# Four instead of two buffers for the one-hot matrices of a graph kernel's last sum

## What was changed

The two f32 tensors `ohf` and `scaled` have the same shape (two buffers of a group each). In the last stage the one-hots of groups 0 and 1 of a half now go to `ohf` and those of groups 2 and 3 to `scaled`, whose earlier users have finished by then. VectorE waits for the group four back instead of two back. The third layer's sums keep `ohf` alone.

```diff
+        def hotf(q):
+
+            return (ohf, scaled)[q // 2][:, q % 2, :, :]
+
...
                         for q in range(GPH):
-                            n, p = 2 * GPH * i + GPH * h + q, q % 2
+                            n = 2 * GPH * i + GPH * h + q
                             if q == 0:
                                 dve.wait_ge(sem(f"msg_loaded{h}"), 16 * i + 16)
-                            if not (first and h == 0 and q < 2):
-                                dve.wait_ge(sem("acc3"), n - 1)
-                            nc.vector.tensor_tensor(ohf[:, p, :, :], iota[:, :].unsqueeze(1).to_broadcast([P, GT, P]),
+                            if not (first and h == 0):
+                                dve.wait_ge(sem("acc3"), n - 3)
+                            nc.vector.tensor_tensor(hotf(q), iota[:, :].unsqueeze(1).to_broadcast([P, GT, P]),
                                                     ring[:, h, q * GT:q * GT + GT, D:MW].to_broadcast([P, GT, P]),
                                                     ALU.is_equal).then_inc(sem("weighted3"), 1)
...
                     for t in range(GT):
-                        last = pe.matmul(PS[:, bass.ds(blocks[t] * D, D)], ohf[:, q % 2, t, :], ring[:, h, q * GT + t, 0:D],
+                        last = pe.matmul(PS[:, bass.ds(blocks[t] * D, D)], (ohf[:, q % 2, t, :] if L == 2 else hotf(q)[:, t, :]), ring[:, h, q * GT + t, 0:D],
                                          start=False, stop=True, skip_group_check=True)
                     last.then_inc(sem(f"acc{L}"), 1)
```

## The program it belongs to

```python
def _L3_gnn_ref(all_emb, edge_index, edge_type, weight):
    head, tail = (edge_index[0], edge_index[1])
    edge_relation_emb = weight[edge_type]
    neigh_relation_emb = all_emb[tail] * edge_relation_emb
    res_emb = jax.ops.segment_sum(neigh_relation_emb, head, num_segments=all_emb.shape[0])
    return res_emb
...
x = _layernorm(x + _L3_gnn_ref(x, edge_index, edge_type_24, L3_gnn_weight), axis=-1)
```

## Baseline

| what | before |
|---|---|
| timed runs, us | 7004.22, 7005.23, 7005.53 (median 7005.23) |
| span of the profiled execution (its time on the chip by the trace), us | 6993.8 |
| busy over the span | TensorE 3427.8 (49%), VectorE 3226.7 (46%), ScalarE 1340.9 (19%), GpSimd 4547.2 (65%) |
| stretch 6600 to 6950 us: matmuls L1570, busy | 57.30, 76.83, 76.39 in each 100 us, then 40.13 in 50 us |
| one-hots of the last stage, L1036 | 208, 691 ns each, 141.6 us together |
| matmuls of the last stage, L1570 | 1664 records, 314 ns each by the record |
| mean granted clock of TensorE, 6700 to 6900 us | 0.88 and 0.91 of full speed |

### One profiled run, no edit

One profiled execution on the slowest core, in us unless ns is written; L12 is line 12 of the kernel. 1 busy time (PEld: TensorE's weight loads), 2 busy tenths in 40 slices (PEclk: granted clock), 3 DMA queues, 4 the chain that ended last, 5 costly groups with the idle time before them and its releaser, 6 DMA issues. The chain is left out here.

```text
span 6993.8 us, 108716 instructions
## 1 busy us (share of the span) xinstructions
PE 3427.8 (49%) x33505; PEld 2686.3 (38%) x33640; DVE 3226.7 (46%) x6523; ACT 1340.9 (19%) x3067; POOL 4547.2 (65%) x4437
## 2 busy tenths in 40 slices
PE   0222222599999767754444444233333344444376
PEld 0222221355555466643344333222222333333365
DVE  6100000477777788885666666232344422222244
ACT  0000000122222145533444332000000122222100
POOL 4677777677777445537777772777777477777600
PEclk9999999555555555555555556666656677777788
DMA  5222221344444434423322323222211222222265
GB/s 100 83 81 80 84 79 56 115 129 131 129 125 132 111 123 138 138 78 75 76 74 74 74 74 92 61 52 52 51 48 48 51 74 76 73 74 77 74 161 138
DMA packets 343925, 622.99 MB, mean 89 GB/s; under 512 B 78949, under 2 KB 234503, under 8 KB 323760
## 3 DMA queue, kind: packets, MB, share of 16 engines
q1 hardware_dynamic: 198076, 331.89, 15.0%
q0 software_dynamic: 135616, 233.91, 14.6%
q10 hardware_dynamic: 10164, 56.28, 2.0%
HBM read 398.59 MB, written 225.12 MB: 89 GB/s over the span
## 5 line engine op out<-in xcount | busy, mean ns | idle before, releaser
L462 POOL DMA_INDIRECT ring<-node_rows,idx_ring x1664 | 1693.7, 1018 | 624.7 <-issue 521.5
L462 POOL DMA_INDIRECT ring<-rel_rows,idx_ring x832 | 818.2, 983 | 382.4 <-issue 381.2
L488 POOL DMA_INDIRECT messages<-ring,idx_ring x832 | 826.3, 993 | 326.7 <-issue 325.7
L1570 PE MATMUL PS<-ring,ohf 128*128 128x128 f32 x3328 | 598.9, 346 | 877.0 <-DMA ring<-rel_rows,idx_ring 699.7
L445 POOL DMA_INDIRECT records<-ring,idx_ring x832 | 809.3, 973 | 303.1 <-issue 262.6
L1570 PEld LDWEIGHTS PS<-ring,ohf 128*128 128x128 f32 x3328 | 538.6, 250 | 937.7 <-issue 931.0
L686 DVE TENSOR_REDUCE hbuf<-PS 128x1024 f32 (+1 forms) x416 | 505.4, 1223 | 167.2 <-PE PS L1449 138.3
L1362 PE MATMUL PS<-wea,scaled 128*128 128x8 f32 x832 | 186.0, 362 | 774.0 <-DVE ring L618 774.0
L838 DVE TENSOR_SCALAR ohf<-iota,rec 128x128 f32<-128x128 f32 x832 | 237.2, 366 | 709.9 <-PE PS L1570 700.8
L1449 PE MATMUL PS<-apartT,ohT 48*128 48x128 bf16 x3328 | 503.9, 305 | 55.3 <-issue 54.4
L1362 PEld LDWEIGHTS PS<-wea,scaled 128*128 128x128 f32 x832 | 181.3, 330 | 794.2 <-issue 731.7
(11 more groups left out here) (258 smaller groups left out, 7010.2 us busy)
## 6 DMA issues: line engine op xcount, KB each, us to landing
arena<-hotT_rows SPq DMA_DIRECT2D x156, 512.0 KB, 3.7
edge_rows<-ring SPq DMA_DIRECT2D x52, 1056.0 KB
ring<-edge_rows SPq DMA_DIRECT2D x52, 1056.0 KB, 4.9
messages<-att ACTq DMA_DIRECT2D x52, 1032.0 KB, 8.9
ring<-messages SPq DMA_DIRECT2D x52, 1032.0 KB, 5.7
ring<-node_rows,idx_ring POOLq DMA_INDIRECT x1664
hotT_rows<-arena SPq DMA_DIRECT2D x52, 512.0 KB, 3.0
arena<-in_edge_attr_dram SPq DMA_DIRECT2D x52, 492.0 KB
```

The source lines that it names most:

```text
L462: pool.indirect_dma_start(out=ring[:, h, t, 0:w], out_offset=None, in_=table, in_offset=bass.IndirectOffsetOnAxis(ap=idx_ring[:, h, t:t + ...
L488: pool.indirect_dma_start(out=messages[:, :], out_offset=bass.IndirectOffsetOnAxis(ap=idx_ring[:, h, t:t + 1], axis=0), in_=ring[:, h, t, ...
L1570: last = pe.matmul(PS[:, bass.ds(blocks[t] * D, D)], ohf[:, q % 2, t, :], ring[:, h, q * GT + t, 0:D], start=False, stop=True, skip_group_ ...
```

## Forecast, written ahead of the run

The last stage was taken as bound by one ring half's loop of load, first one-hot, four matmul groups and next load, some 13.1 us. Saving 26 x 0.17 = 4 us gave 7001 us, between 6987 and 7008.

## Measured

The kernel needs nearly the same time, 0.17% more.

| what | before | after |
|---|---|---|
| median of 20 runs each, us | 6997.51 (6991.74 to 7005.53) | 7010.13 (7001.23 to 7015.24) |
| ratio after/before, 95% interval | | 1.0017 [1.0010, 1.0024] |
| span of the profiled execution, us | 6993.8 | 7012.2 |
| last stage, first load issued to residual added (one profile each), us | 6618.4 to 6962.5 = 344.1 | 6623.5 to 6980.9 = 357.4 |
| granted clock in that stage | 0.88 | 0.75 |

The kernel became 0.17% slower, some 12.6 us. In the profiles the last stage alone is 13.3 us longer; the other 5.1 us between the two spans lie ahead of the stage, in work that is the same, and the medians do not show them.

The account below looks back on a forecast made before the run.

Parts of the forecast that it names:

- within 0.2%: Whole kernel: time predicted to change by no more than 0.2% either way, chance 0.85.
- What bounds the stage: Last stage: loop of one half's load, first one-hot, four matmul groups and next load, some 13.1 us, 26 times.
- The gap that two buffers leave goes: Last stage, before a half's third or fourth group: four buffers remove a 0.23 or 0.30 us gap, 0.17 us a pass.
- TensorE will only wait longer for the load: Last stage: load, 1.4 us hand-over and matmul count stay; TensorE's longer wait was given no cost.
- The other side: Last stage: longer critical load and lost full-clock starts, 10 + 5 us, 7020 us; chance 0.05 of over 0.2% slower.
- 5 us for the clock: Last stage: passes starting at full clock (12.14 us instead of 13.17) would start low, adding 5 us.
- 10 us for a longer load: Last stage: the second half's load runs into the critical one, lengthening it by 0.4 us, 10 us in all.
- the good side: Last stage: low clock falls in the hidden half, some 20 passes save a further us each, about 6983 us.

## Review

### Why the prediction was wrong

The prediction was 7001 us, 4 us less than the 7005 us then known, in a range of 6987 to 7008; beside the 20 runs of before (6997.5 us) the change cost 12.6 us, and 7010 us lies above the range. That it would stay within 0.2% was right by the ratio, 1.0017, though its interval reaches 1.0024.

- **What bounds the stage: right.** A pass is one turn over the two halves of the ring; on its path lie one half's load, the hand-over (its first one-hot), that half's four groups of matmuls, and the next load, behind which the other half is hidden. All of the loss lies in that loop: 13.08 us a pass before, 13.64 after, 25 times.
- **The gap that two buffers leave goes: right, and of some worth.** It was forecast to give 0.17 us a pass. With TensorE kept at its full clock by extra matmuls in the wait, the first half's 32 records took 4.48 us with four buffers and 4.80 us with two, and the kernels 6963 to 6965 us against 6974 us: 9 to 11 us for four buffers, where 4 were forecast.
- **"TensorE will only wait longer for the load": this step failed.** It took the longer wait as free and the matmuls behind it as unchanged or shorter (5.9 us less 0.17). The wait grew from 2.3 to 3.8 us, the granted clock fell to 0.50 inside it in 23 of 26 passes, and the four groups behind it took some 6.3 us; at the full clock they take 4.48. The mean before was 13.08 - 0.17 - 5.72 - 1.44 = 5.75 us (a pass less the start of the load, the load and the hand-over), since 6 passes kept the clock and most others lost it for half as long. So 0.56 us a pass were added where 0.17 were to be saved.
- **The main cause is the clock of TensorE.** With matmuls on zeros filling the wait, the same four-buffer kernel, its burst of one-hots and its loads unchanged, fell from 7010 us to between 6963 and 6965 us, and the stage's granted clock went from 0.75 to 0.98 or 0.99. The two-buffer kernel fell only from 6997 to 6974 us with the same filling. So the low clock cost 45 to 47 us with four buffers and 23 us with two; the 22 to 24 us more, less the 9 to 11 us that the buffers save, leave some 13 us: the loss that was measured, 12.6 us. With four buffers but VectorE held back as before, the time was 6995.5 us, ratio 0.9998 [0.9989, 1.0007], clock 0.88. That leaves neither the second tensor nor the traffic (the burst and the loads) as a cause.
- **The other side was named, for the most part with the wrong price.** As its strongest rival the prediction gave 7020 us: 5 us for the clock, from the few passes at full clock that could be lost, and 10 us for a longer load, which did not come (5.7 us before, 5.8 after). That 7020 lies near the measured 7010 is luck. It took the other passes as starting at the low clock already, with nothing more to lose. The trace of before shows 18 of them starting at the full clock, losing it up to 1.7 us after the first matmul and having it back before the half ends (1.00 at 6718.2 us, 0.50 at 6719.0, 1.00 at 6722.2); after the change the low stretch is twice as long. Its sum on the good side is also off by 2 us (7001 less 20 is 6981, not 6983).
- **What stays open.** With two buffers and the wait lengthened by 1.53 us the kernel took 7047.7 us, 12 us beyond the delay itself, but its clock was 0.84 and not 0.75: with waits as long as in the changed kernel (3.5 to 4.0 us) the clock fell well inside the wait in 10 passes only, against 23. The longer wait thus lowers the clock, but its length alone does not set the loss. In the changed kernel the falls come 13.65 us apart and the passes are 13.64 us long, so that each fall meets the wait at nearly the same place; whether that, or the quicker, gapless work ahead of the wait, makes the rest was not tested. Nor was it shown why some passes with a wait of 2.3 us keep the clock and others do not.

The Trainium skill (TensorE: Matmul & The Clock Gate, section "HAM oscillation — how this bites in real kernels") describes loops in which TensorE waits for a transfer in every turn, the clock gate closes in the wait, and each turn starts cold. The trace of the changed kernel agrees: after two waits of 3.83 and 3.69 us, the half that follows ran at 0.60 and 0.59 of the clock.

### What to carry to other kernels

Where TensorE waits for a load in every pass, closing small gaps in its work need not come for free: they turn into a longer single wait, and the clock can fall there and be paid for on the path. Read the granted clock of the stretch behind the wait before counting a faster second half as neutral, and compare the same records at both levels (here 6.3 and 4.48 us for 32). Filling the wait with a few matmuls whose result nobody reads held the clock and was worth more than the buffers: 6964 us with both, 6974 us with the filling alone, 6997 us with neither.

### What was not expected of the hardware

Six matmuls of 512 columns on zeros, 1.46 us of work in each pass, were enough: the clock was 0.99 of full from 6624 to 6930 us, and 11 or 14 gave no better time (6964.9, 6963.2 and 6965.4 us).

At the same full clock 16 of the f32 records take 2.24 to 2.29 us in a half that begins with TensorE waiting for its one-hot, be it for only 0.30 us, but 1.95 us in the half that follows the slow one in the changed kernel, and in a half right behind 14 extra matmuls, whose one-hots were written while TensorE was still busy. What in TensorE's supply makes the difference of 0.3 us, no run here tells.
